# Four weight pieces split in the first mixer, two low halves made in the first cross attention

### Which function is being tuned?

```python
x = x + tanh(g_xattn[0]) * mlstm(_layernorm(x), ctx, ctx, ...)          # first mixer, 4 heads
x = x + tanh(g_ffn[0]) * moe(_layernorm(x), ...)                        # 8 experts, 128 -> 512 -> 128
x = x + tanh(g_xattn[1]) * attention(_layernorm(x), ctx, ctx, ...)      # first cross attention, 16 heads
x = x + tanh(g_ffn[1]) * moe32(_layernorm(x), ...)                      # 32 experts and a shared one

def moe(x, ...):
    h = gelu(einsum('nd,edf->enf', x, w1) + b1)
    out = einsum('enf,efd->end', h, w2) + b2
    res = x + out
    normed = (res - mean(res)) * rsqrt(var(res) + 1e-6)
    y = einsum('end,ne->nd', normed * gamma + beta, gates)              # gates: softmax of the best 2 of 8
```

### Which lines change?

The first mixer's ScalarE makes the high halves of pieces 0 to 3, three of them between the exponentials of the heads, instead of pieces 0 and 1 behind them. GpSimd makes low halves 0 and 1 there, ahead of the reciprocal root (L328) instead of low half 0 behind it. In the expert layer ScalarE makes the quarters of pieces 4 to 7 behind the gelus, where it made those of 3 to 6 with piece 2 ahead and piece 7 behind; GpSimd makes low halves 2 to 5 behind experts 0, 1, 3 and 5. Low halves 6 and 7 are made in the first cross attention, behind its normalization.

```diff
@@ first mixer, scalar
             nc.scalar.activation(dT[r % 2][:, N:W3], lg[:, N:W3], ACT.Exp, bias=aT[:, 1, r:r + 1]).then_inc(s_d, 1)
-        for p in range(2):
-            L.make_hi(nc, act, p)
+            if r:
+                L.make_hi(nc, act, r - 1)
+        L.make_hi(nc, act, NH - 1)
@@ first mixer, pool
+        for p in range(2):
+            L.make_lo(nc, pool, p)
         pool.wait_ge(s_ss, 1)
         nc.gpsimd.tensor_tensor(ss, ss, k.mhalf[:, 0:T * NH], ALU.pow).then_inc(s_rs, 1)
-        L.make_lo(nc, pool, 0)
@@ first expert layer, scalar
-        L.make_hi(nc, act, 2)
         f.inputs_scalar(act)
...
                 if i % 2:
-                    L.make_hi(nc, act, 3 + i // 8, i // 2 % 4, 4)
+                    L.make_hi(nc, act, 4 + i // 8, i // 2 % 4, 4)
...
-        L.make_hi(nc, act, 7)
@@ first expert layer, pool
-        for p in (1, 2):
-            L.make_lo(nc, pool, p)
         for e in range(E):
...
-            if e % 2:
-                L.make_lo(nc, pool, 3 + e // 2)
-        L.make_lo(nc, pool, 7)
+            if e in (0, 1, 3, 5):
+                L.make_lo(nc, pool, 2 + (e + 1) // 2)
@@ attention_stage, with pieces=(6, 7) for the first cross attention
     def pool(pool):
         ln_pool(nc, k, pool, a.ln)
+        if pieces:
+            pool.wait_ge(k.ln_xn, T * (a.ln + 1))
+        for p in pieces:
+            k.loads.make_lo(nc, pool, p)
         a.pool(pool)
```

More of the change, by code:

```diff
@@ L1449, in choice_vector, with attention_stage @@
         dve.wait_ge(self.s_sel, 1)
-def attention_stage(nc, k, a, add, prep=()):
+def attention_stage(nc, k, a, add, prep=(), pieces=()):
     def tensor(pe):
@@ L1675, in program @@
         stages = [mlstm(nc, k, early[0]), normed_experts(nc, k, 1, early[1:]),
-                  attention_stage(nc, k, att[0], 2, [ContextChoice(nc, k, att[1], att[2:], (0, 1))]),
+                  attention_stage(nc, k, att[0], 2, [ContextChoice(nc, k, att[1], att[2:], (0, 1))], (6, 7)),
                   gated_stage(nc, k, 3, gated[0], late[0:1]),
```

### What does the profiler show before the change?

The page is one execution under the profiler, slowest core; times in us unless marked ns, Lnnn a source line. Parts: engine busy times, 40 slices in busy tenths (PEclk is TensorE's granted clock), DMA queues, the critical chain, the costliest instruction groups (busy, mean ns, idle before and its releaser), DMA issues.

```text
span 342.5 us, 5270 instructions; the slowest of 8 cores (338.9 to 342.5 us)
## 1 busy us (share of the span) xinstructions
PE 252.1 (74%) x2007; PEld 176.4 (52%) x2007; DVE 223.3 (65%) x534; ACT 159.3 (47%) x275; POOL 107.3 (31%) x84
## 2 busy tenths in 40 slices
PE   7694799904665889999947566976767994856776
PEld 3483499902244566777533345643554562435453
DVE  2618738996989663445469895369784243989682
ACT  4346588801656157676044480336344321647030
POOL 5005617771256004356000571005450000157100
PEclk9856589975987699999996885566655696768698
DMA  7996153973000000920000000000000000000000
GB/s 153 310 320 190 35 171 93 286 263 111 0 0 2 2 0 19 346 83 1 2 0 0 0 2 2 0 14 2 2 2 21 12 0 0 0 2 4 0 2 15
DMA packets 7106, 21.13 MB, mean 62 GB/s; under 512 B 1188, under 2 KB 3620, under 8 KB 6440
## 3 DMA queue, kind: packets, MB, share of 16 engines
q1 hardware_dynamic: 7080, 20.78, 20.0%
HBM read 19.99 MB, written 0.13 MB: 59 GB/s over the span
## 4 chain that ended last, share of the span: by engine, by line
PE 49%; DVE 37%; ACT 5%; issue 4%; POOL 3%; DMA 2%; SPq 1%; DVEq 0%; ACTq 0%; POOLq 0%
PE ps L492 11%; PE ps L760 10%; DVE small L1321 7%; DVE PL L1379 5%; PE ps L1151 4%; PE ps L536 3%; PE ps L1175 3%; DVE NM L1335 3%; DVE small L1333 3%; PE ps L735 2%; PE ps L1126 2%; PE ps L100 2%; DVE PH L1376 2%; DMA consts<-in_consts 2%; DVE PH L637 1%
## 5 line engine op out<-in xcount | busy, mean ns | idle before, releaser
L1294 POOL TENSOR_TENSOR PL<-P,PH 128x1024 f16<-128x1024 f32 (+1 forms) x24 | 50.1, 2103 | 85.6 <-ACT P L1284 85.6
L1321 DVE TENSOR_REDUCE small<-ps 128x2 f32<-128x512 f32 x64 | 41.7, 686 | 8.7 <-PE ps L1151 8.5
L163 POOL TENSOR_TENSOR w_lo<-ring,w_hi 128x1024 f16<-128x1024 f32 (+1 forms) x17 | 34.7, 2051 | 26.6 <-ACT ring L156 26.6
L492 PE MATMUL ps<-x_hi,w_hi 128*128 128x256 f16 x129 | 37.3, 289 | 3.0 <-DVE P L836 1.3
L492 PE MATMUL ps<-x_hi,w_lo 128*128 128x256 f16 x129 | 37.5, 291 | 0.0
L492 PE MATMUL ps<-x_lo,w_hi 128*128 128x256 f16 x129 | 37.5, 291 | 0.0
L1284 ACT ACTIVATE P<-ps 128x1024 f32<-128x1024 f32 x32 | 32.8, 1025 | 7.7 <-PE ps L1175 7.6
L1151 PE MATMUL ps<-KZ,Qs 128*128 128x256 f16 x128 | 29.9, 348 | 8.6 <-DVE small L1321 5.5
L1283 ACT ACTIVATE PH<-ps 128x1024 f16<-128x1024 f32 x24 | 24.6, 1026 | 22.9 <-PE ps L1175 22.8
L760 PE MATMUL ps<-PH,w_down 128*128 128x256 f32 x112 | 33.1, 425 | 0.6 <-DVE PH L856 0.6
L1196 PE MATMUL ps<-V,PH 128*128 128x9 f16 (+1 forms) x256 | 23.0, 170 | 11.9 <-DVE PL L1379 11.2
(11 more groups left out here) (266 smaller groups left out, 546.5 us busy)
## 6 DMA issues: line engine op xcount, KB each, us to landing
ring<-in_l1f_up SPq DMA_DIRECT2D x9, 512.0 KB, 5.2
w_down<-in_l1f_dn SPq DMA_DIRECT2D x1, 2304.0 KB, 17.0
ring<-in_l0f_up SPq DMA_DIRECT2D x4, 512.0 KB, 10.2
w_down<-in_l0f_dn SPq DMA_DIRECT2D x1, 2048.0 KB, 20.6
l0f_aux<-in_l0f_aux SPq DMA_DIRECT2D x1, 1108.0 KB, 14.8
gating<-in_gating SPq DMA_DIRECT2D x1, 1056.0 KB, 23.4
w_down<-in_l2f_dn SPq DMA_DIRECT2D x1, 1024.0 KB, 9.5
ring<-in_l2f_up SPq DMA_DIRECT2D x2, 512.0 KB, 8.0
```

Source lines behind the costliest of these rows:

```text
L163: nc.gpsimd.tensor_tensor(self.k.w_lo[:, at:at + n], self.k.ring[:, p % RING, 0:n], self.k.w_hi[:, at:at + n], ALU.subtract).then_inc(self ...
L492: ins = nc.tensor.matmul(out, w[:, at:at + P], x[:, :], start=(n == 0), stop=(n == 2))
L1294: nc.gpsimd.tensor_tensor(k.PL[:, u % 4, a:], k.P32[:, u % 4, a:], k.PH[:, u % 4, a:], ALU.subtract).then_inc(self.s_lo, 1)
L1321: nc.vector.tensor_reduce(self.mx[:, g % 2, :, j], k.ps[:, j % 2, :].rearrange("p (t n) -> p t n", t=T), X_AXIS, ALU.max).then_inc(self.s_ ...
```

### How fast was the old version?

| | |
|---|---|
| time, median of 3 runs | 345.34 us (343.65 to 354.29) |
| profiled execution, slowest core | 342.5 us span (cores 338.9 to 342.5) |
| PE busy | 252.1 us, 74% |
| VectorE (DVE) busy | 223.3 us, 65% |
| ScalarE (ACT) busy | 159.3 us, 47% |
| GpSimd (POOL) busy | 107.3 us, 31% |
| first mixer ends with x at | 32.60 us |
| first expert layer ends with x at | 78.57 us |
| low halves (L163) | 17, 34.7 us in all, 2051 ns each in the mean |

### What happened to the run time?

The edit cost 0.74% of the run time.

The changed kernel takes 347.1 us (median of 20 runs), the kernel before 345.15 us (20 runs): a ratio of 1.0074, 95% interval 1.0049 to 1.0099. It is slower by 0.7%, which is more than the measurement is uncertain and less than 2%. Now and then an execution of any of these kernels comes out some per cent longer; the medians count such executions, the ratios and their intervals leave them out. The profiled execution has a span of 344.8 us on its slowest core, 342.5 us before.

What follows compares the result with a forecast made beforehand. The first expert layer was taken as paced in turn by ScalarE, TensorE and, from about 60 us, VectorE's statistics. 4.6 + 1.0 - 3.7 + 1.3 = +3.2 us, less 1.2, gave +2.0: 347.3 us, range 342.0 to 351.5.

Steps and rivals of the forecast that it cites:

- main step: First expert layer: ScalarE's third gelu waits for piece 4's load and starts at about 46.4 us, 4.6 us later.
- The gain at the front: First mixer: low half 0 no longer holds L379, some 1.9 us given back; the early gains vanish in the load wait.
- The layer's end: End of the expert layer: two low halves are gone, about 1.9 + 1.8 = 3.7 us back.
- The attention: First cross attention: two low halves behind the normalization, about 81 to 85.3 us, over the packing of the queries; 1.3 us lost.
- The 1.2 us that VectorE was to catch up: Deduction from the summed +3.2 us for what VectorE catches up, say 1.2 us, leaving +2.0 us.
- The 1.0 us for the slower clock and the extra low half: First experts: TensorE may return at the lower clock after standing still, plus one more low half between them; 1.0 us added.
- The case for a gain: Piece 4 lands early or the experts catch up the whole wait: 1.9 + 0.8 + 3.7 - 1.3 = 5.1 us won, 340.2 us.
- up to 1 us against the second low half in the mixer: First mixer: low half 1 may cost up to 1 us of the 1.9 us given back.

### Why was the prediction right in its time, and which of its steps were off?

The forecast was 347.3 us, within 342.0 to 351.5, against 347.1 measured. Its main step held. Three of its smaller terms were mis-sized, and part of the agreement is luck.

**The main cause is a wait for a load.** The change takes one more piece out of the expert layer's start, so the first quarter made behind the second gelu is that of piece 4 instead of piece 3. SyncE issues the load of piece 4 only behind sixteen key placements, at 40.86 us, and it lands 4.7 us later. ScalarE works in order, so its third gelu stood behind it: an idle time of 7.16 us, and a start at 46.25 us instead of 41.76. The forecast said 46.4 us, from the time of issue, the duration of such loads and 0.7 us for the quarter; it put the issue 0.4 us too early and the load 0.5 us too long, and the two made up for each other. On the eight cores the load took 3.7 to 5.6 us from its issue to its first use, so the size of the wait differs by core: 4.63 to 7.35 us. With the loads of pieces 4 and 5 issued ahead of the placements and nothing else altered, the changed kernel took 339.54 us, 1.8% below the kernel before (ratio 0.9822, 0.9736 to 0.9908). With only the fourth high half made ahead in the kernel before, so that the same wait appears alone, it took 350.16 us (ratio 1.0148).

**The gain at the front was real, and hidden.** The forecast gave 1.9 us back in the first mixer, and let the wait swallow them. With two high halves made in ScalarE's idle time between the exponentials and their low halves ahead of GpSimd's reciprocal root, and nothing else of the change, the kernel took 343.55 us for 345.2 (ratio 0.9943, 0.9916 to 0.997). In the full change the mixer ended 1.86 us earlier too, but the third gelu waited for a load whose time didn't move with it. That step held.

**The layer's end held.** The forecast had 3.7 us back from two low halves that no longer stand in VectorE's way behind the last expert; from the last sum to x it was 3.55 us instead of 7.21. With these two put back there, it was 7.21 us again.

**The attention was under-sized: 1.3 us forecast, 2.12 measured.** The step named the packing of the queries as what the two low halves would hold up. What they held up were preparations ahead of it in VectorE's order, of 128x4 elements and for later stages: 2.09 and 2.17 us for 0.22 and 0.28. Two more stood behind them, and the packing of the queries behind all four: it started 7.45 us behind the layer's x, for 5.64 us before. Whether the packing would itself have been held up isn't shown. With the two low halves put back at the layer's end the attention took 36.20 us, near the 36.08 of the kernel before. The cost is also partly chance: seven of the eight cores took 38.2 to 38.4 us and one 35.53. There, further on in the attention, a TENSOR_SCALAR of 128x8 elements started 0.08 us ahead of a GpSimd subtraction and took 0.17 us; on the slowest core it started 0.16 us behind the subtraction's start and took 1.99 us.

**The 1.2 us that VectorE was to catch up didn't come.** Between the first and the last expert's sum lay 24.23 us before and 24.25 after, and 24.25 with the wait taken away. With the same wait alone, in the kernel before, it was 24.86 us. Nothing of a late start was made up for.

**The 1.0 us for the slower clock and the extra low half was too much on the slowest core, and nearly right over all eight.** From the third gelu to the first sum the slowest core took 4.89 us before and 5.16 after, so only 0.3 us more, and no extra low half shows between the sums. But that core had a low clock before the change too: its stretch was granted 0.59. The eight cores took 3.27 to 5.29 us before, at 1.00 to 0.54, 4.45 us in the mean; after, all took 5.16 to 5.48 us, at 0.50 to 0.55, 5.33 us in the mean. That is 0.9 us more, and the stretch is the longer, the lower the granted clock. On the slowest cores the two terms together came to +0.3 us where -0.2 was forecast.

**Part of the result is luck.** Up to the end of the first attention the changed kernel was behind by 3.24 us in the trace, the forecast by 2.0; the traces' own difference at the end was 2.3 and that of the medians 1.95. The rest of the kernel gave 0.9 us back without being touched, within what it differs by from core to core (225.0 to 228.3 us before). Without that the forecast would have been 1.2 us too low, still inside its range.

**The case for a gain** said that the kernel would reach 340.2 us if the load came early or the wait was caught up. With the loads issued early it took 339.54 us. The number is nearly met, its terms less so: up to the first sum the profiled execution was 4.2 us ahead of the kernel before, where the case had 1.9 us and a further 0.8 without a stated source; the layer's end gave the 3.7 us, the attention took 1.9 instead of 1.3, and the untouched rest was 1.4 us longer.

### What carries over to other kernels?

When work that depends on a load moves to an earlier place in an engine's order, look up when that load is issued and by which queue, not only whether the engine has time for it: here a move that freed 1.9 us ahead and 3.7 us behind lost to a 7.16 us wait, and moving two issues ahead of sixteen others in the queue turned a kernel of 347.1 us into one of 339.54. In this layer a delay at the start was carried to the end in full (24.2 to 24.9 us between its first and last sum, whether it began early or late), so compare the times between its first and its last step before counting on a recovery. And when a GpSimd operation is set beside VectorE's work, read the tiny operations that stand first in VectorE's order, for they can take its whole length and hold the important one up.

### What did the runs show of the hardware that wasn't expected?

A GpSimd subtraction of 128x1024 f32 holds up some VectorE operations that start behind it for its whole 2.1 us and others not at all. The held operation's own duration grows. Held were a TENSOR_SCALAR from SBUF (2.09 us for 0.22) and a TENSOR_TENSOR with both inputs in SBUF (2.34 us for 0.42, L379 in the kernel before). Not held was the SCALAR_TENSOR_TENSOR of 128x384 that reads one input from PSUM (L367). The timeline of the changed kernel, in the first mixer:

```profile
18.64 2.12 POOL L163 TENSOR_TENSOR w_lo<-ring,w_hi 128x1024 f16<-128x1024 f32 x1 [12.49 <-ACT ring L156]
...
20.62 0.56 DVE L367 SCALAR_TENSOR_TENSOR P<-ps,P 128x384 f32<-128x384 f32 x1 [3.28 <-ACT P L318]
...
22.50 2.13 POOL L163 TENSOR_TENSOR w_lo<-ring,w_hi 128x1024 f16<-128x1024 f32 x1 [1.73 <-ACT ring L156]
...
23.61 0.56 DVE L367 SCALAR_TENSOR_TENSOR P<-ps,P 128x384 f32<-128x384 f32 x1 [2.44 <-ACT P L318]
```

The second ran wholly beside a low half, the first for its first 0.14 us. Both took 0.56 us, as without one. The forecast had put up to 1 us against the second low half in the mixer; none of it was lost.

The Trainium skill, page "SBUF — State Buffer", section "SBUF: two separate sides", has a rule for it: VectorE and GpSimd share a pair of ports under an exclusive lock, which VectorE needs for operations in a two-port mode or with two inputs in SBUF, while GpSimd reads SBUF. The trace agrees: of the held operations one has both inputs in SBUF and the other is a single-source f32 operation there, and the free one has one input in PSUM.

TensorE's clock was still low behind the standstill. In the changed kernel it was granted 0.50 in the 2 us ahead of the standstill and in it, and the sixteen down products of the first expert, 1.25 us behind it, span 3.31 us at 0.57. They span 3.00 us at 0.63 before the change, where TensorE had stood for 1.09 us, and 2.15 us at 0.90 with the loads issued early, where it had stood for 0.30 us.
